# Ending the norm of a sum in one VectorE operation, with the orders of five engines chosen anew

### What is the reference?

```python
def layernorm(x, gamma, beta):
    mu = jnp.mean(x, axis=-1, keepdims=True)
    var = jnp.var(x, axis=-1, keepdims=True)
    return (x - mu) * jax.lax.rsqrt(var + EPS) * gamma + beta
...
for l in range(attn_w.shape[0]):          # 3 layers
    si = x @ attn_w[l, :d]
    sj = x @ attn_w[l, d:]
    scores = si[:, :, None] + sj[:, None, :] + attn_b[l]
    scores = jnp.where(scores >= 0, scores, 0.2 * scores)
    scores = jnp.where(mask, scores, -jnp.inf)
    attn = jax.nn.softmax(scores, axis=-1)
    agg = jnp.einsum('bij,bjd->bid', attn, x)
    h = layernorm(x + agg, g1[l], beta1[l])
    ff = jax.nn.gelu(h @ W1[l] + b1[l], approximate=False) @ W2[l] + b2[l]
    x = layernorm(h + ff, g2[l], beta2[l])
...
h = jnp.maximum(_layernorm(x, axis=-1), 0.0)
x = x + _L0_gnn_ref(adj, h, ...)          # graph attention, 4 heads, then 1
h = jnp.maximum(_layernorm(x, axis=-1), 0.0)
x = x + _L1_gnn_ref(h, adj, ...)          # the three layers above
h = jnp.maximum(_layernorm(x, axis=-1), 0.0)
x = x + _L2_gnn_ref(h, adj, ...)          # graph attention, additive scores
h = jnp.maximum(_layernorm(x, axis=-1), 0.0)
x = x + _L3_gnn_ref(h, adj, ...)          # attention with bilinear scores, elu
```

### What does the change do?

For the norms of sums, "stat" becomes "spread" and "norm" becomes "even". "spread" has the same two VectorE operations and two of the four GpSimd columns. "even" is one VectorE tensor_scalar in place, (r - mean) * rstd, which takes the mean straight from the moments. What waited for the activation (the turn on TensorE, the scores and the residual on VectorE, the x step on GpSimd) now waits for "even". Norms n0 to n3 stay. The order words of all five engines, with the banks of the products, are other words throughout; only the first lines are shown.

```diff
@@ turned(): after(t)
-            do("stat", k, t)
+            do("stat" if k[0] == "n" else "spread", k, t)
             for i in ((), (0,), (1,), (2, 3))[t]:
-                do("norm", k, i)
+                do("norm" if k[0] == "n" else "even", k, i)
@@ graph_steps(): behind(t) and the loop over tiles
-            do("norm", b, t)
+            do("even", b, t)
...
-            do("stat", b, t)
+            do("spread", b, t)
@@ MERGES
-    "POOL": ("0111000110222220012000000000010020001111000011100002121221111222221121221201100100100022220222200000"
+    "POOL": ("0011100110222220012000000000020000012222101110202202210201121220012212111202222001001111111000000000"
-    "DVE": ("0111010010022212211111110000111000111011100011110002101000221112000111122211120000011011110000000222"
+    "DVE": ("0011111000022222010000011100111100020000211121112000000000111111222211100011100002222220000002220000"
...
@@ GpSimd
+                elif name == "spread":
+                    k, t = n
+                    c = norm_c[u]
+                    pool.wait_ge(*by("DVE", "spread", u, n, g))
+                    pool.tensor_tensor(c[:, 0, t:t + 1], mv[u][:, t, 1:2], c_eps[:, :], ALU.add).then_inc(s_pool, 1)
+                    pool.wait_ge(*by("POOL", name, u, n, g, "added"))
+                    pool.tensor_tensor(c[:, 1, t:t + 1], c[:, 0, t:t + 1], c_half[:, :], ALU.pow).then_inc(s_pool, 1)
@@ ScalarE, "norm"
-                    act.activation(normed_place(u, k, t), measured(u, k, t), ACT.Relu if k[0] == "n" else ACT.Identity,
+                    act.activation(normed_place(u, k, t), measured(u, k, t), ACT.Relu,
                                    bias=norm_c[u][:, 2, t:t + 1], scale=norm_c[u][:, 1, t:t + 1]).then_inc(s_act, 1)
@@ TensorE, "turn"
-                    b = begin(by("ACT", "norm", u, (of, t), g))
+                    b = begin(by("DVE", "even", u, (of, t), g) if of[0] == "a" else by("ACT", "norm", u, (of, t), g))
@@ VectorE
-                elif name == "stat":
+                elif name in ("stat", "spread"):
...
+                elif name == "even":
+                    k, t = n
+                    dve.wait_ge(*by("POOL", "spread", u, n, g))
+                    r = R1(u, t)
+                    dve.tensor_scalar(r, r, mv[u][:, t, 0:1], norm_c[u][:, 1, t:t + 1], ALU.subtract, ALU.mult
+                                      ).then_inc(s_dve, 1)
@@ waits in "x" (GpSimd), "score" and "resid" (VectorE)
-                    by("ACT", "norm", u, (f"a{...}", t), g)
+                    by("DVE", "even", u, (f"a{...}", t), g)
```

More of the change, by code:

```diff
@@ L218 @@
     "SP": {"load": (), "fetch": (), "projections": (), "store": ()},
-    "POOL": {"mask": ("ones1", "mask"), "stat": ("added", "root", "rstd"), "xbias": ("xbias",), "bias2": ("bias2",), "veil": ("veil",), "ones2": ("ones2",),
+    "POOL": {"mask": ("ones1", "mask"), "stat": ("added", "root", "rstd"), "spread": ("added", "root"), "xbias": ("xbias",), "bias2": ("bias2",), "veil": ("veil",), "ones2": ("ones2",),
              "sum": ("sum",), "fold3": ("scaled",), "hres": ("mul", "hres"), "x": ("mul", "x"), "unmask": ("unmask",)},
@@ L226 @@
             "hT", "haT", "h", "dots")},
-    "DVE": {"mask": ("edges",), "stat": ("stat", "moments"), "cols1": ("cols1",), "max": ("max",),
+    "DVE": {"mask": ("edges",), "stat": ("stat", "moments"), "spread": ("stat", "moments"), "even": ("even",), "cols1": ("cols1",), "max": ("max",),
             "shift": ("low", "shift"), "sub": ("sub",), "gather": ("inverse", "gather"), "elu": ("less", "elu"), "score": ("score",),
@@ L235 @@
 MERGES = {
-    "SP": ("0111110000222220000000000111111111212222222220000000000111111111122222222220000000000111111111100000"
-           "000002222222222111111111102000000000222222222111110200202022"),
-    "POOL": ("0111000110222220012000000000010020001111000011100002121221111222221121221201100100100022220222200000"
[L239 to L284, removed]
@@ L285 @@
-    "PE": ("ajkdengpijklmnopqbcedbnohikfejxonmhbqhdginimbghqnkmqrqrxgekmatwuikpdabgkmpndbgdkvrvtqrgfbgfqvgfwqfwx"
-           "atpfajhfahvawxvacgancgahvusbgaxvsuliljiligjlirtsqbhsedwsqnrsrxundgqsjpmdvikwbhmvdqconjpqudcgfdcgfrhi"
-           "mdcgviurxlkonqubplcwnmabxtvukgarplvsewjnkioxtbfcaghlgervhgecadbfpgecalrfhwusidrvhgecadjnxfawmcbdfikp"
-           "wmrlnakhugjalvsruxtoqnwkjmhlifgcjmlhanwsbutxnjagcenardxgcuidgkbhedgbhnacaelojhansgbnxfwudidkjalcjxvg"
-           "eadcxgbfmicgrvechgtrqnheghtrqndbawdehdkghfgbmfdfcpfawfetfchfqhbecnotqhrnecghlaekjofxleipclbfiptgekjn"
-           "ipkmdwjnjihcjmdgjnahcuihsbhdgjhdjfeoqshlbnuoiklpjngqlprnlpmswxqjnmjswfpmqsbdnopuqsrduqopglkbeadpohkf"
-           "jmdqpnrwxtjmjivxgjlvukjokihvlmbokiptejosahtenrgsqxlmjnswqtxmjfwqdpsuvwarvtkopijlvsoxqnertwvkjhelsnpu"
-           "oejsquacadfsxgrsadpfwqdrwcprqvtrsvmwxitrsvgxtbcfuapwtrkvmhaodrsfmpwjikuwxlrkitukiopjnsiwpbdusnaopbde"
-           "cfaofhrafxbafdhbamkwfdcfprqegklnbepioktbtivgkaomcigmcghbdfcamohlfcahrefhsodfdbexsodficdrhcnwhdbchuac"
-           "wadxufacfdcrdafclifcfdaosvebtqshvujloahbdknmoqxrdkapnewkjlihfegcjlichnmgkpvokrolqoehvsbdigmhsjdignmp"
-           "jinlkwupivlsxqjwmndmkxniwmxnlmkqropmovsxijmiotbnikgnbplkpqgnmjlkfxiewjvlkabheondcgarxdkoaufbkhdgavkm"
-           "jnxtwkmqbvhlugsbinpdgjmsiwfxlrcgfeadprswhvaudxqrcthgsrfexwcavmhcqeqdqjqorqvpsudbwqvdpmroafdcbxuqvwhd"
-           "cmwrfxtcwvxecuwbdcafuwurdcdauvwurdhkedqvrqeprslfruvrfqwfspfutbagchfbmlawxfrmdaghcvjdfhdimkpbfdjoaukf"
-           "ahvjocuhinjgchdgmcdgctqvgchgtibhnbcgdpeqrfcgdxmafrswdxmavbcvwthvwtuqbcxvwbluachfgblmqegspfdbegnikplj"
-           "eofmalbgfeikpbgnmlbqkhgfedcrqpadovebcaduxwvrsateqprstuqofxbclmawvjcxleaonjcxlmqdgfcjpeqbhelobpmlojpm"
-           "vsaloljxefkitwrxuknqtgubkhfqtmgjhnalejnlkopiebntwxejqnljsfedfghikelifsghmndghamncdgjeheanknlgexfgikl"
-           "ifmxlolkbqblnolbsobpngbedachgnjmakxgadvbgimkxiefkbeoacbaonhutacfaxugtsfabgxmfbvgelchgcvgbufgalpkubfw"
-           "alpcebntgaxsurindpkmjwqovhmcdarompcdirwnlcmxifbgcdeqfjdounptctabsdgmnxabslwuvxsqjwlmpkiwrfotkuxqojkv"
-           "xtiwnrtxorulkruqrevwtavrsvpusguqurfuxustoabvpukatrvgedpqkbvqgedpvsijnpomtkqorfmkoptqjnmtkghqrvuwxkwt"
-           "ijnxwtusijvxwidukjnpolqomsloulojnlxqkmgbvlikpewtjkvquxojtcufptwuqkvlwmqkvlomjpiklvoupikloxljlnuliolp"
-           "blnsuipdmijfmxoikdmiosxvmoirwsdxfminmjwidnspmjoankhebglqcvxgerklomqfhklgebkafhlomjinhikdgnikmjplofik"
-           "mbhlwvasmprdofaehsjlonpaecjtaekpbaegchbvdadewkxbanmlgcrqxfuwtkripsngtbqcpfwdbqcehfdgrqsxfdwfbdausedh"
-           "ewvhacdhujdwfdaxujdgfxediecrrbwewhbwlkquvrwlxqcejgpqkloivurnxsodeafxswdxmkhqvdbghqvedsjoptcvujntkeda"
-           "ewxrtnswtaepuwnusutgjquqxsdgfeqrhcqrhdwnmsarxlgfesbaholkonmrixntmivmikomijxtfkokmqbplvswuxqjlvcxirvh"
-           "gutsahwrvautchgbfaufdsafdhgrucafrdhwusqvrdvxgrvxusadwrvaxucdgbfaxfesafedgrxcafredwxsqvrevtgrvtxsqegr"
-           "vthsqegbfdhsdahdahuwbfcdaxegrvstuqhgrvuqbfxuqsrxudwvwqcrwdxrx"),
@@ new lines @@
+    "SP": ("0011111000222220000000000121222112211221122110000000000222222222211111111110000000000222222222211111"
+           "111110000000000222222122221111111110000000000111112020202020"),
+    "POOL": ("0011100110222220012000000000020000012222101110202202210201121220012212111202222001001111111000000000"
+           "0000002222222222220222220020020002000011111111000101110000011111110100000000001110000011111211112222"
+           "2221111111122220000022022212221111111111122211111222220222200002202220000000000000000211121121220020"
+           "0000000000000000022222122222221122110000020020221122000022111111102222211110111102202022220002000222"
+           "2222000000000222000002222222222222222200000011111111211112221121121012121222020002222200000100001111"
+           "0000000011111111111111122222000200000000000000100011111112111122220010111221222002222000222200002222"
+           "0000000011111122222222222200220200202022021000011110000011111111122211110010222221122221002222022221"
+           "1111111222221111220222002200111001000222122000011100000000222220000002000000111000011000011111111111"
+           "0111100200000000022220000222000022121222111111211121220001121112220022222111112020102222222222222000"
+           "0000001000001110111111111122211111111222221112222111110221112122221200001110101001010000222000000001"
+           "1111111111122111111110220020022220000000222212110000010001111211212202000000012000011100000000112111"
+           "1122221222222222000000020221200002111122200000111111111111111112000002222222022222222222211111111111"
+           "1111011211100000000000020211111111000111102200002221111111122220000022222000220000200000100101111111"
+           "11100011111000002000022000000002222200022220000022202200000000"),
@@ new lines @@
+    "ACT": ("0001011100010111200221000220020210001111101121000010022111100011111102200202000001111112011120222222"
+           "2000200202000000222000220220000002002202221122200001102222222012221012221122222220011111000022112111"
```

(98 more changed lines are left out.)

33 lines of the change are left out of this document (removed).

### What did one profiled run look like?

How to read it: one execution, slowest core, us unless ns; L and a number is a source line. 1 busy time by engine, 2 the same in 40 slices (tenths; PEclk the granted TensorE clock), 3 DMA queues, 4 the chain that set the end, 5 groups by cost and what they waited for, 6 DMA issues and landing times.

```text
span 3261.8 us, 46256 instructions
## 1 busy us (share of the span) xinstructions
PE 3165.6 (97%) x15136; PEld 2360.9 (72%) x15136; DVE 2132.5 (65%) x6818; ACT 2100.7 (64%) x3587; POOL 1682.5 (52%) x3832
## 2 busy tenths in 40 slices
PE   7999999999999999999999999999999999999998
PEld 5876767777776767767877767777667776876765
DVE  5685656667766676666775657765756665786556
ACT  6665556757766767757775567758557646775543
POOL 3156755454555454563457662363754663455662
PEclk9899999999999999999999999999999999999999
DMA  6000000010000000000000010000000001000000
GB/s 201 1 1 1 1 7 26 8 33 27 1 8 20 14 14 14 7 23 25 12 1 1 7 33 27 19 15 1 1 20 14 1 9 44 14 7 7 1 7 20
DMA packets 44163, 56.48 MB, mean 17 GB/s; under 512 B 4112, under 2 KB 33680, under 8 KB 43920
## 3 DMA queue, kind: packets, MB, share of 16 engines
q1 hardware_dynamic: 43920, 53.51, 5.1%
HBM read 45.11 MB, written 8.39 MB: 16 GB/s over the span
## 4 chain that ended last, share of the span: by engine, by line
PE 72%; ACT 9%; DVE 9%; POOL 8%; issue 2%; DMA 0%; SPq 0%; DVEq 0%; POOLq 0%; ACTq 0%
PE ring L879 62%; PE ring L874 8%; POOL norm_c L704 2%; POOL Z L730 1%; ACT Z L824 1%; DVE Z L1084 1%; ACT Z L808 1%; DVE stats L1062 1%; ACT Z L829 1%; DVE G L1165 1%; POOL norm_c L706 1%; ACT Z L819 1%; ACT L841 1%; POOL HX L753 1%; POOL HX L751 1%
## 5 line engine op out<-in xcount | busy, mean ns | idle before, releaser
L879 PE MATMUL ring<-HX,Z 128*128 128x257 f32 x3072 | 702.4, 382 | 10.5 <-ACT Z L819 8.0
L879 PE MATMUL ring<-Z,FW 128*128 128x512 f32 x1536 | 691.7, 593 | 1.2 <-ACT Z L786 1.1
L701 POOL TENSOR_TENSOR norm_c<-mv,c_eps 128x1 f32<-128x1 f32 x640 | 138.8, 217 | 1034.4 <-DVE mv L1064 902.0
L879 PEld LDWEIGHTS ring<-HX,Z 128*128 128x128 f32 x3072 | 575.4, 190 | 110.3 <-ACT Z L819 16.9
L778 ACT ACTIVATE G<-G,norm_c 128x256 f32<-128x256 f32 x384 | 229.5, 599 | 459.5 <-POOL norm_c L706 458.7
L879 PEld LDWEIGHTS ring<-Z,FW 128*128 128x128 f32 x1536 | 279.9, 190 | 281.3 <-issue 271.2
L704 POOL TENSOR_TENSOR norm_c<-norm_c,c_half 128x1 f32<-128x1 f32 x640 | 368.1, 575 | 0.0
L879 PE MATMUL ring<-FW,V 128*128 128x256 f32 x1536 | 362.8, 379 | 0.0
L730 POOL TENSOR_TENSOR Z<-Z,MT 128x512 f32<-128x512 f32 x256 | 291.5, 1167 | 137.3 <-ACT Z L812 137.3
L1154 DVE RECIPROCAL rden<-ring 128x1 f32<-128x1 f32 x640 | 103.1, 161 | 348.1 <-PE ring L879 346.8
L879 PEld LDWEIGHTS ring<-FW,V 128*128 128x128 f32 x1536 | 291.8, 190 | 39.7
(11 more groups left out here) (122 smaller groups left out, 6089.0 us busy)
## 6 DMA issues: line engine op xcount, KB each, us to landing
V<-in_adj SPq DMA_DIRECT2D x16, 1024.0 KB, 5.4
X<-in_x SPq DMA_DIRECT2D x64, 128.0 KB, 2.2
out<-G SPq DMA_DIRECT2D x64, 128.0 KB, 1.7
FW<-in_L_gnn_W SPq DMA_DIRECT2D x6, 1024.0 KB, 9.0
V<-in_L_gnn_W SPq DMA_DIRECT2D x16, 256.0 KB, 2.8
V<-in_L_gnn_attn SPq DMA_DIRECT2D x16, 256.0 KB, 3.1
W<-in_L_gnn_W SPq DMA_DIRECT2D x2, 512.0 KB, 7.8
s_row<-in_L_gnn_attn_w SPq DMA_DIRECT2D x6, 128.0 KB, 8.5
```

The costliest lines, as they stand in the source:

```text
L879: ins = pe.matmul(b, left, right, start=(k == 0), stop=(k == len(lhs) - 1))
```

### How long did it take before?

| | before |
|---|---|
| median of 3 runs | 3262.18 us |
| profiled execution, its own time | 3263.56 us |
| its span in the trace | 3261.8 us |
| TensorE matmuls busy | 3165.6 us (97%) |
| VectorE busy | 2132.5 us (65%) |
| ScalarE busy | 2100.7 us (64%) |
| GpSimd busy | 1682.5 us (52%) |
| mean granted TensorE clock | 0.992 |

### Did it help?

Run time went up by 1.1%.

The changed kernel takes 3297.67 us (median of 4 runs, 3297.01 to 3300.73) against 3261.62 us before (median of 4 runs too, one more than at the time of the prediction): 36 us slower, a ratio of 1.0113 with a 95% interval of 1.0095 to 1.0130. The profiled execution took 3297.01 us, with a span of 3295.3 us and a mean granted clock of 0.986 (0.992 before).

What follows compares the result with a forecast made beforehand. TensorE was taken to bound the kernel; 3 to 6 us from the shorter norm and 5 to 8 us from the new orders gave 3262 - 11 = 3251 us, with a range of 3222 to 3274 us.

Steps and rivals of the forecast that it cites:

- The orders: New order of all five engines: taken to give 5 to 8 us, as slack on ScalarE and GpSimd makes fewer conflicts.
- The shorter norm: Norm latency behind the moments, some 0.6 us shorter per norm; TensorE feels little, so worth some 3 to 6 us.
- The operation's size: The 384 new VectorE operations, taken as 294 ns each, about 113 us, bringing VectorE from 65% to near 69%.
- none of these three engines sets the end: Claim that ScalarE, GpSimd and VectorE do not set the end; what counts is the latency of a norm.
- The way to the other side: VectorE's new operation waits for GpSimd's pow, holding up evictions: 0.04 us in each of 384 norms, near 3277 us.
- The granted clock: TensorE's clock, falling to 0.67 at 140 to 160 us before; the new order of the engines can move it.
- TensorE bounds the kernel: TensorE is busy 3165.6 of 3261.8 us, leaving 96 us of idle time.
- little of its waiting was for this norm: TensorE waited 4.6 us for normalised G, 5.9 us for scores; its largest wait, 21.8 us, belongs to unchanged norms.

### Why was the prediction wrong?

The main cause is the new orders of the engines. With the new operations in the old orders the kernel took 3276.8 us, and with both new 3297.7 us; the old operations in the new orders took 3318.1 us against some 3263 before. So the orders cost 21 us with the new operations and 55 us with the old ones. Within the orders, TensorE's word (the order of its steps) with its banks seems to weigh most, but that is less firm: with the words of VectorE, ScalarE and GpSimd sorted by one rule behind either TensorE word, the new one cost 34.7 us (3365.9 against 3331.2), and the rule's words are 48 us worse than those of before.

- **The orders were forecast to give 5 to 8 us: wrong, and this is the step that failed.** The reasoning was that more slack on ScalarE and GpSimd makes fewer conflicts while the matmuls stay the same. But the slack of an engine's total does not tell where TensorE has to wait, and the matmuls did not stay as they were: the same 15,136 were busy for 3190.9 us and not 3165.6, and as long, 3191.0 us, when the old operations ran in the new orders. In the three stretches where the orders differ most (600 to 800, 1600 to 1800, 2000 to 2200 us) TensorE idled 31.6 us where it had idled 11.6, and 33.4 us with the old operations in the new orders; over the whole span its idle time grew by 8 us only.
- **The shorter norm was forecast to be worth 3 to 6 us: wrong in sign for the old orders.** Alone in them it cost 13.6 us, and under the re-sorted words 18.8 us. In the new orders it won 20 us against the old operations. It has no one price apart from the order it runs in, and each of these prices holds one choice among many of where the operations stand.
- **The operation's size was off.** It was taken as 294 ns from a tensor_scalar with two constants. With two per-partition columns it took a median of 384 ns and a mean of 446 after, 523 in the old orders. Worked on one of the 256 columns at the same place, which leaves out the rest of the normalisation, it brought the kernel to 3252.8 us, 24 us below the full operation and 11 us below the kernel before. So with so short an operation the shorter norm would have paid. That "none of these three engines sets the end" was read from totals; with VectorE at 70% busy, the length of one of its operations still moved the end by 24 us.
- **The way to the other side named the right engine and the wrong cause.** It had VectorE held up by GpSimd's power and gave 3277 us; that the new operations in the old orders took 3276.8 us is a coincidence. The wait is there (35.5 us in the changed kernel, 100 us in 125 waits in the old orders), but with the same 100 us of waiting and a one-column operation the time fell by 24 us.
- **The granted clock was rightly named as something the order can move**: 46 us were lost to it after, 26 before. But it is a companion of the gaps: with 574 idle transposes on TensorE in 75 of the gaps the loss fell to 20 us, and the kernel still took 3296.3 us.
- **That TensorE bounds the kernel and that little of its waiting was for this norm held**: its wait for the normalised tile was 4.6 us before and 9.9 us after (5.3 for the new operation, 4.6 for the norm that stays on ScalarE).

What stays open is why the new orders are worse in themselves. The trace shows, at 2111 us, one graph beginning while the other two end layers; no run moved one graph's phase alone. A rival to it is ScalarE: with the new orders it loads its activation tables 257 times and not 227, 38 us more, and no run changed that alone. The number of loads does not decide by itself, since the kernel with words sorted by the rule and the old TensorE word had 187 loads and took 3331.2 us.

### What carries over to other kernels?

When a change comes with orders chosen anew, run its halves crosswise (new operation with old order, old operation with new order) before believing either; here the operation costs 14 us in one order and saves 20 us in the other. Do not forecast an order by the busy shares of the engines; where TensorE's long products fall beside the other graphs' serial chains is the better thing to look at, though here that is an inference from the trace. Before spending work on a low clock, fill the gaps with idle matmuls once: if the time stays, the clock is a symptom.

### What was not expected of the hardware?

The same VectorE tensor_scalar on 256 columns is much slower beside GpSimd work. With the new operations in the old orders, 172 of its 384 executions overlapped no two-operand GpSimd operation (a tensor_tensor) in the trace and took a mean of 412 ns; the other 212 took 613 ns, up to 1257. On one column none took more than 275 ns. The Trainium skill, "SBUF — State Buffer", section "Who interferes with whom", says that tensor_scalar can enter a mode that uses the port pair VectorE shares with GpSimd, and that whichever engine comes second then blocks fully. The trace agrees in kind: 201 ns more on the mean when they overlap. It agrees on who waits, too: the 156 executions that began while the GpSimd operation was already running took a mean of 692 ns, and the 56 in which the GpSimd operation began later took 393.

A tensor_scalar with two per-partition columns took longer than one with two constants: on 128x256, about 412 ns beside no GpSimd operation against a median of 294 ns. With the two columns it took 272 ns already on one column of data. The two also differ in their arithmetic (subtract and multiply against minimum and add), so it is not shown that the scalars make the difference.
